# Loading the second granule of x right behind the first in a three-layer CIN kernel

### What is the reference?

```python
def _cin_layer(W, b, xk, x0):
    return jnp.einsum('ohm,bhd,bmd->bod', W, xk, x0) + b[None, :, None]
h1 = _cin_layer(W1, b1, x0, x0)
h2 = _cin_layer(W2, b2, h1, x0)
h3 = _cin_layer(W3, b3, h2, x0)
pooled = jnp.concatenate([h1, h2, h3], axis=1).sum(axis=2)
y = pooled @ W_out + b_out
```

### What does the change do?

SyncE loads granule 1's x right behind granule 0's, ahead of `rolls_f`, with a semaphore of its own for granule 0. ScalarE's and POOL's operations on granule 1's parts are taken out of chunks 0 and 1 and put into the setup. The later granules keep their places, apart from the counts on `x_in`.

```diff
             sp.dma_start(w3_sb, W3.rearrange("o h m -> o (h m)")).then_inc(w3_in, 16)
-            load_x(0)
+            load_x(0, x0_in)
+            load_x(1, x_in)
             sp.dma_start(rolls_f[:], rolls_in).then_inc(rolls_in_sb, 16)
-            sp.wait_ge(x_in, 16)
+            sp.wait_ge(x0_in, 16)
             rep(0, 0)
             stack_kinds(0, 0, 0)
...
-            load_x(1)
...
-                sp.wait_ge(x_in, 16 * (G + 2))
+                sp.wait_ge(x_in, 16 * (G + 1))
                 sp.nop(nofuse=True)
                 if ahead:
-                    load_x(G + 2)
+                    load_x(G + 2, x_in)
...
             x_low(0, 0)
+            x_low(1, 1)
+
+            pool.wait_ge(sq_lo_done, 1)
+            sq_low(1, 1)
             low_of(0, 0, AC)
...
-                    if g < 2 and first:
-                        (x_low, sq_low)[g](1, 1)
...
             x_high(0, 0)
             square_high(0, 0)
             square_full(0, 0)
+            x_high(1, 1)
+            square_high(1, 1)
+            square_full(1, 1)
...
-                    if g == 1 and first:
-                        square_full(1, 1)
...
-                    if g == 0 and first:
-                        x_high(1, 1)
-                        square_high(1, 1)
```

More of the change, by code:

```diff
@@ L134, in build @@
         low_hi_done, low_ready = sem("low_hi_done"), sem("low_ready")
-        x_in = sem("x_in")
+        x0_in, x_in = sem("x0_in"), sem("x_in")
         x_hi_done, x_lo_done = sem("x_hi_done"), sem("x_lo_done")
@@ L180, in _, with load_x @@
             x_dram = x.rearrange("(G j g) m d -> G (g m) j d", j=BJ, g=QUADS)
-            def load_x(G):
+            def load_x(G, landed):
                 sp.dma_start(x_cols(G).rearrange("p (j d) -> p j d", d=EMB),
-                             x_dram[bass.ds(G, 1)].rearrange("o p j d -> (o p) j d")).then_inc(x_in, 16)
+                             x_dram[bass.ds(G, 1)].rearrange("o p j d -> (o p) j d")).then_inc(landed, 16)
             def rep(G, g):
@@ L306, in x_high @@
             def x_high(G, slot):
-                act.wait_ge(x_in, 16 * G + 16)
+                if isinstance(G, int) and G == 0:
+                    act.wait_ge(x0_in, 16)
+                else:
+                    act.wait_ge(x_in, 16 * G)
                 nc.scalar.activation(parts[:, slot, 0, :].bitcast(F32R), x_cols(G), ACT.Copy).then_inc(x_hi_done, 1)
@@ L400, in sum_x @@
             def sum_x(G):
-                dve.wait_ge(x_in, 16 * G + 16)
+                if isinstance(G, int) and G == 0:
+                    dve.wait_ge(x0_in, 16)
+                else:
+                    dve.wait_ge(x_in, 16 * G)
                 nc.vector.tensor_reduce(x_sum[:, bass.ds(G * BJ, BJ)], x_cols(G).rearrange("p (j d) -> p j d", d=EMB),
```

### Where does the old version spend its time?

How to read it: one execution, slowest core, us unless ns; L and a number is a source line. 1 busy time by engine, 2 the same in 40 slices (tenths; PEclk the granted TensorE clock), 3 DMA queues, 4 the chain that set the end, 5 groups by cost and what they waited for, 6 DMA issues and landing times.

```text
span 275.5 us, 3785 instructions
## 1 busy us (share of the span) xinstructions
PE 262.6 (95%) x1182; PEld 214.8 (78%) x1182; DVE 205.6 (75%) x197; ACT 212.9 (77%) x224; POOL 225.2 (82%) x122
## 2 busy tenths in 40 slices
PE   0999999889999999999999999999999999999996
PEld 0997787678888878887888788887888788888885
DVE  0067588758887788878886988878877888788782
ACT  0422679986779978898889888998889788878761
POOL 5020679999977999899989999899989998778880
PEclk9999999979999999999999999999999999999999
DMA  7979988098978827885688638882885378800000
GB/s 127 214 177 206 204 181 190 12 208 186 240 167 196 196 49 165 201 190 123 151 201 179 154 86 200 181 198 50 184 200 124 76 171 183 182 0 0 2 0 0
DMA packets 31854, 39.66 MB, mean 144 GB/s; under 512 B 23248, under 2 KB 23392, under 8 KB 31712
## 3 DMA queue, kind: packets, MB, share of 16 engines
q1 hardware_dynamic: 29168, 38.42, 62.7%
q10 hardware_dynamic: 2448, 1.05, 2.0%
q0 software_dynamic: 224, 0.01, 0.1%
HBM read 5.91 MB, written 0.00 MB: 21 GB/s over the span
## 4 chain that ended last, share of the span: by engine, by line
PE 85%; POOL 5%; DMA 3%; DVE 3%; ACT 2%; issue 1%; SPq 0%; ACTq 0%
PE acc L612 20%; PE acc L613 20%; PE acc L616 20%; PE sums L540 10%; PE acc L607 5%; PE acc L606 5%; POOL z_lo L274 3%; PE acc L558 3%; PE acc L549 3%; DMA x_all<-W 2%; DVE z L412 1%; POOL parts L262 1%; POOL parts L257 1%; DMA stack<-parts 1%; POOL z_hi L270 1%
## 5 line engine op out<-in xcount | busy, mean ns | idle before, releaser
L274 POOL TENSOR_TENSOR z_lo<-z,z_hi 128x1024 fp32r<-128x1024 f32 x64 | 154.7, 2417 | 33.9 <-ACT z_hi L330 31.0
L612 PE MATMUL acc<-z_hi,w_hi 128*128 128x512 f32 x256 | 101.9, 398 | 0.3 <-DVE w_lo L486 0.3
L417 DVE TENSOR_TENSOR z_lo<-sums,z_hi 128x1024 fp32r<-128x1024 f32 x64 | 78.1, 1220 | 31.9 <-ACT sums L324 31.7
L613 PE MATMUL acc<-z_hi,w_lo 128*128 128x512 f32 x256 | 101.6, 397 | 0.0
L323 ACT ACTIVATE z_hi<-sums 128x1024 fp32r<-128x1024 f32 x64 | 65.8, 1028 | 38.9 <-DVE z L412 38.9
L412 DVE TENSOR_TENSOR z<-sums,x_rep 128x1024 f32<-128x1024 f32 x64 | 78.0, 1218 | 14.6 <-PE sums L540 14.6
L616 PE MATMUL acc<-z_lo,w_hi 128*128 128x512 f32 x256 | 80.5, 395 | 0.0
L324 ACT ACTIVATE sums<-sums 128x1024 f32<-128x1024 f32 x64 | 65.5, 1024 | 0.0
L612 PEld LDWEIGHTS acc<-z_hi,w_hi 128*128 128x128 f32 x256 | 48.8, 191 | 11.5 <-DVE w_lo L486 0.6
L613 PEld LDWEIGHTS acc<-z_hi,w_lo 128*128 128x128 f32 x256 | 48.8, 191 | 11.1
L616 PEld LDWEIGHTS acc<-z_lo,w_hi 128*128 128x128 f32 x256 | 48.6, 190 | 11.0
(11 more groups left out here) (71 smaller groups left out, 112.0 us busy)
## 6 DMA issues: line engine op xcount, KB each, us to landing
x_rep<-x_all SPq DMA_DIRECT2D x128, 128.0 KB, 2.3
stack<-parts SPq DMA_DIRECT2D x128, 128.0 KB, 2.3
x_all<-x SPq DMA_DIRECT2D x8, 512.0 KB, 4.2
x_all<-W SPq DMA_DIRECT2D x1, 512.0 KB, 5.6
x_all<-W ACTq DMA_DIRECT2D x1, 512.0 KB, 9.1
x_all<-W ACTq DMA_DIRECT2D x1, 256.0 KB, 10.7
turns<-turns_in ACTq DMA_DIRECT2D x1, 256.0 KB, 10.5
rolls_f<-rolls_in SPq DMA_DIRECT2D x1, 128.0 KB, 10.5
```

Of the source, the lines that this page charges most:

```text
L274: nc.gpsimd.tensor_tensor(z_lo[:, s, t, :], z[:, s, t - AC, :], z_hi[:, s, t, :].bitcast(F32), ALU.subtract).then_inc(LO[t], 1)
L417: nc.vector.tensor_tensor(z_lo[:, s, t, :], flat(sums[:, t, :, :]), z_hi[:, s, t, :].bitcast(F32), ALU.subtract).then_inc(LO[t], 1)
L612: nc.tensor.matmul(out(h), w_hi[:, t, :], cut, start=start, stop=False)
L613: nc.tensor.matmul(out(h), w_lo[:, t, :], cut, start=False, stop=False)
```

### How long did it take before?

| what | value |
|---|---|
| median of three runs | 276.48 us |
| profiled execution, own time | 277.32 us |
| its span in the profile | 275.5 us |
| PE (TensorE) busy | 262.6 us (95%) |
| POOL (GpSimd) busy | 225.2 us (82%) |
| ACT (ScalarE) busy | 212.9 us (77%) |
| DVE (VectorE) busy | 205.6 us (75%) |
| mean granted TensorE clock | 0.993 of full |

### What was predicted before the run?

TensorE was taken to bound the steady state, where the change moves nothing. The gain of 7.2 us, less 2.3 in the setup and 0.5 for POOL's lead, made 4.4 us, so 272.1 us, between 269.0 and 275.5.

### Faster or slower?

The kernel now needs 0.8% more time.

The kernel became slower: 278.78 us after (15 runs, 278.04 to 279.24) against 277.04 us before in the same series; the ratio is 1.008 (95% interval 1.0058 to 1.0103).

What follows compares the result with a forecast made beforehand.

Steps and rivals of the forecast that it cites:

- granule 1's parts leave the path ahead of chunk 3: Ahead of chunk 3: parts made in the setup, so `stack` lands long before and chunk 3 gains some 4.2 us.
- The gain of 7.2 us: Chunks 0 to 3: 4.2 us from chunk 3's earlier start, 2.2 from TensorE's clock, 0.8 from the moved subtraction.
- about half a microsecond behind 51.2: Start of chunk 3: right behind chunk 2's last products, after POOL's last low rest at 51.21 us; gains some 4.2 us.
- The credit for the clock: Chunk 3's first matmuls: eleven at 0.2 us saved each if TensorE keeps its clock, about 2.2 us.
- The 0.8 us credited to the subtraction of x that leaves POOL's chunks: POOL's chunks: worth less than its length, as the low rest behind it needs ScalarE's copy; 0.8 us gained.
- The price of 2.3 us in the setup: Setup: rolls queue behind 0.52 MB, 2.8 us at 185 GB/s, with 0.55 us to spare on VectorE; 2.3 us lost.
- where POOL idles: Setup: granule 1's parts are made there in POOL's idle time; no cost was counted for VectorE's copies beside them.
- POOL, with a shorter lead over TensorE, gives back 0.5 us: POOL's lead over TensorE is shortened by the later setup work, which may lose another 0.5 us.
- The prediction's way to slower: Setup and chunks 2 and 3: rolls 8 us late, clock falls; 7.5 us lost, 5 gained, about 279 us; chance 0.08.

### Why was the prediction wrong?

The change made the kernel 0.8% slower, and the prediction was 1.6% faster (272.1 us). The main cause is the setup, in which the weights are built ahead of the first chunk. VectorE's copies that release TensorE's second product there came 5.2 us later (the product began at 19.34 us instead of 14.15), because the rolls (`rolls_f`, the constants that form the rolled sums) landed 4.0 us late behind granule 1's x and because a GpSimd subtraction held VectorE's cast of the rolls for 1.8 us. Chunks 0 to 3 gave back only 4.7 us.

- **That granule 1's parts leave the path ahead of chunk 3, that TensorE's pause there goes and TensorE keeps its clock: right.** The wait of 2.16 us for `stack` is gone, and the dozen matmuls behind it run at 0.23 us instead of 0.43; the granted clock between 56 and 100 us was 0.96 before and 1.00 after.
- **The gain of 7.2 us: too large, 4.7 us measured.** The step that failed is "about half a microsecond behind 51.2": TensorE was taken to have finished chunk 2 as soon as POOL's last low rest was there, at 51.2 us. It was itself behind by then and worked until 53.76 us, so the wait for `stack` was 2.16 us and not 4.2. The credit for the clock (2.2 us) measured 1.79. The 0.8 us credited to the subtraction of x that leaves POOL's chunks measured next to nothing: from chunk 0's second rolled sum to the end of chunk 2 TensorE took 17.55 us before and 17.52 after. The remaining 0.7 us came in chunk 0, where TensorE's matmuls reached their full rate sooner. The prediction had no such term, and with the same parts in the setup and other start times of the rolls and of GpSimd it did not recur, so that part of the gain counts as luck.
- **The price of 2.3 us in the setup: mis-sized, 5.2 us measured.** One part is the late rolls. The prediction priced the 0.52 MB ahead of them at the mean rate, 2.8 us. They landed 4.0 us late. SyncE began to issue them at 6.02 us instead of 2.27, as its issue of granule 1's x took 3.70 us; from there to landing they took 10.7 us, and 10.5 before. Between the landing of granule 0's x and that of the rolls the DMA engines moved 1.23 MB, of which granule 1's x and the rolls are at most 0.66; the rest, 0.29 MB of it from ScalarE's queue, the prediction left out. How the delay divides between these was not tried. With the load moved alone, and granule 1's parts still made in the chunks, the second setup product began 2.85 us late, and the kernel took 280.99 us, 1.011 of before.
- **A term that was missing: GpSimd's operations in the setup were taken to cost nothing, "where POOL idles".** POOL did idle, but VectorE, which was on the chain, did not. GpSimd's subtraction began 0.4 us ahead of VectorE's cast of the rolls, and the cast took 2.13 us instead of 0.30. With GpSimd held back until VectorE's copies were done and the transfers left as changed, the cast took 0.29 us, the second setup product began at 17.57 us, and the kernel took 278.29 us, 1.0015 of before. With the rolls loaded first and GpSimd not held, the same happened to two other copies (2.58 and 2.60 us instead of 0.41 and 0.55), and the kernel gained some 2.5 us: 275.05 us, 0.992 of before. With the rolls first and GpSimd held, the setup had its old length (first main product at 28.61 us, 28.89 before), and the kernel took 274.40 us, 0.989 of before.
- **That POOL, with a shorter lead over TensorE, gives back 0.5 us: not shown.** From chunk 4 to the last chunk another 0.64 us were lost, but the profile shows no wait of TensorE for POOL there, before or after. Where they come from stays open.

The sum as it turned out in the profiled executions, up to TensorE's last rolled sum, is 5.20 us lost in the setup, less 4.69 gained in chunks 0 to 3, plus 0.64 lost later, so 1.15 us slower; the timed medians differ by 1.7 us.

The prediction's way to slower had the right place, late rolls, but asked for 8 us of delay and a new pause of the clock. Neither came; 4.0 us and a held cast were enough. That its 279 us lies beside the measured 278.78 is chance.

### What carries over to other kernels?

GpSimd idled in the setup, and yet it was not free to use: look at which VectorE copies run on the chain at such a time, since GpSimd's work beside them stretched a cast of 0.30 us to 2.13 here, up to the end of GpSimd's subtraction. A load put ahead in the queue delayed what stood behind it (the rolls by 3.5 to 4.0 us), so ask which of these the chain needs first, and put the small one that releases the chain ahead of the large one. And the gain from taking a wait away is the idle time that the waiting engine shows at that place (2.16 us here), with what its clock gives back (1.79 us), and not the distance between two other engines' ends (4.2 us).

### What did the runs show of the hardware?

The copies and casts of VectorE with source and result in SBUF that began beside a running GpSimd subtraction ended just behind it: the cast of 128x256 at 18.90 us with GpSimd ending at 18.75 (0.30 us when alone), and the copy of 64x768 at 23.29 with GpSimd ending at 22.88 (0.55 us when alone). The profile shows this as a long busy time and not as a wait, so no line of the waits names it. A copy out of PSUM kept its length beside GpSimd (0.18 us at 13.35 us, with the rolls first). So did the reduction over x and GpSimd's subtraction beside each other (1.20 us from 17.47 us on, and 2.37 us from 17.62 on, with the rolls first and GpSimd held). The other way round, with GpSimd held and the transfers left as changed, its subtraction that began at 17.50 us, beside VectorE's subtraction of two SBUF tiles (17.34 to 18.55 us), took 3.27 us instead of 2.35.

The Trainium skill, page "SBUF — State Buffer", section "Who interferes with whom", states that a VectorE copy, cast or tensor-scalar in a two-port mode, or an operation with two SBUF inputs beside a GpSimd one that reads SBUF, contends with GpSimd for a shared pair of ports, that the one that issues first keeps it for its whole instruction, and that a reduction never contends on trn2. These traces agree in both directions: 2.13 us against 0.30 where GpSimd was first, 3.27 against 2.35 where VectorE was, and for the reduction no hold either way, 1.20 us beside 2.37. Which mode VectorE's copies ran in, no run here shows.

A high rate of all DMA engines did not mean that the rolls came soon: between 12.3 and 16.8 us after the change all DMA engines together moved 269 GB/s, more than the 177 of the first 32 us, and yet the rolls, 0.13 MB behind 0.52, took until 16.77 us.
